# Head norms and variances: eleven Newton steps on DVE, or one power instruction on GpSimd

## The chip, the cores and the metric

The kernel runs on one core of one Trainium2 chip. Its time is the device time of one execution in microseconds (us). The core has engines that each run their own instruction stream in order and meet only through semaphores: PE (TensorE, matrix products), DVE (VectorE), ACT (ScalarE), POOL (GpSimd), and SP, which issues DMAs.

## The reference

The program is one transformer block on 8 sequences of 512 tokens of width 128. Each sequence (a batch below) is gated by its own six vectors, which come from a small product with a conditioning vector.

```python
h = layernorm(x) * (1 + ca) + sa                     # LN1, over 128 features
x = x + ga * attention(rmsnorm(h))                   # 16 heads of 64, softcap 50
h = layernorm(x) * (1 + cb) + sb                     # LN2
x = x + gb * moe(h)                                  # 16 experts of 64, top 4, and a shared MLP

# inside attention: each head of q and k is scaled to unit norm
norm = jnp.linalg.norm(x, axis=-1, keepdims=True)
normed = x / jnp.maximum(norm, 1e-12)
```

Three things need a power -1/2: the variance of LN1, the variance of LN2 (one number for each token), and the sums of squares of the heads of q and k. The mean square of the RMS norm needs it too: its root scales v. The kernel computes x ** -0.5 for all of them from a small tile of numbers, 128 partitions wide.

## The kernel before, in words

Tokens lie on the partitions: a batch of 512 tokens is 4 tiles of 128. Work goes in slots. A slot (b, h) handles head h of batch b on all engines; 16 slots are a batch, and the batches in the middle run in a hardware loop. In one slot

- PE multiplies k by q of the next head (`scores`), multiplies the probabilities by v for the head before (`values`), and projects q, k and v of heads that come 8 to 12 slots later;
- ACT applies tanh and exp to the scores (lines 480 and 489), and copies projections out of PSUM;
- POOL, in this order: squares q and k of a tile of tokens for slot h + 11 (`sq`, line 427), multiplies k by its gain (line 431), rounds the probabilities to 16 bits (`ph`, line 438, waits for ACT's exp), scales q and k of slot h + 7 by the inverse norms `hn` (line 457), and splits them in an upper and a lower half (`qks`, lines 462 and 466);
- DVE sums the squares (`ss`, line 990), finishes v (`Vl`, line 1001), computes the lower half of the probabilities (`pl`, line 1019, waits for `ph`), and divides the output by its row sum (lines 1030 and 1032).

In slots 6 to 14 the feed-forward part of the batch before runs beside this (`gate_up`, `gate`, `hidden`). It has one PSUM bank for its products, so that PE, ACT (line 572) and DVE (lines 1047 and 1053) take turns on it, twice in a slot. Routing is in slots 5 and 6 on DVE.

The norms come in groups of four heads. A group is 128 x 32 sums of squares. In the slots h = 0, 4, 8 and 12, DVE clamps the sums into `nx` (line 1103) and then calls `inverse_root` (lines 909 to 924), which makes a first guess with an integer shift and a subtraction, and refines it with three Newton rounds of three instructions: eleven small instructions, each of which waits for the one before. In h = 0 the tile is 36 wide, since the LN1 variances of the next batch are in it, and in h = 4 the mean squares of the RMS norm are. The steps are spread over the places p = 1 to 7 of a slot (`between`), or in h = 8 and 12 over that slot and the next one. The result is copied to `hn` (line 1115), on which POOL waits one slot later. LN2's variances go through eleven steps of their own in slot 3, 128 x 4. Then `standardize` (line 939) scales the tokens: LN1 in slot 1, LN2 at the end of slot 3.

Nothing reorders instructions: the order on an engine is the order in which the code is written, and a wait holds everything behind it on that engine.

Of the kernel before, what the change touches and what calls it, by code (L numbers as in the profile page):

```python
# [33 lines left out]
P = 128  # L34
# [6 lines left out]
GH = 4  # L41
# [21 lines left out]
VEC_STEPS = 147  # L63
# [3 lines left out]
def block_kernel(nc, x, wqkv, wo, wg, wu, wd, wr, gq, gk, nw, ebias, cT, wmod, out):  # L67
    ctx = ExitStack()
    with ctx:
# [43 lines left out]
        hn = sb("hn", [P, NW])  # L113
# [5 lines left out]
        ny = sb("ny", [P, NW + 2 * NT])  # L119
        nt_ = sb("nt_", [P, NW + 2 * NT])  # L120
# [68 lines left out]
        with nc.Block() as block:  # L189
# [13 lines left out]
            def _(pool):  # L203
# [3 lines left out]
                pool.memset(ones[:], 1.0).then_inc(built, 1)  # L207
                pool.memset(eq[:, :, :, 0:E], 0.0).then_inc(built, 1)
                pool.memset(cT_sb[:], 0.0).then_inc(built, 1)
                pool.memset(Vh[:, :, :, DH:DH + 1], 1.0).then_inc(built, 1)  # L210
                pool.wait_ge(built, 7)
# [4 lines left out]
                pool.wait_ge(built, 9)  # L216
                for r in range(2):
                    v = spread0.rearrange("p (e i) -> p e i", i=I_MOE)
                    pool.affine_select(out=v, in_=v, compare_op=ALU.not_equal, fill=1.0,
                                       base=-E * r, pattern=[[-1, E], [0, I_MOE]],  # L220
                                       channel_multiplier=1).then_inc(built, 1)
                    pool.wait_ge(built, 10 + r)
# [6 lines left out]
            def _(dve):  # L229
# [7 lines left out]
                dve.wait_ge(built, 12)  # L237
# [43 lines left out]
        ms_rdy = sem("ms_rdy")  # L281
        rV_rdy = sem("rV_rdy")
# [104 lines left out]
        with nc.Block() as block:  # L387
# [25 lines left out]
            def _(pool):  # L413
                def slot(b, h):
# [36 lines left out]
                    if live(b, h, 7):  # L451

                        par, t, a = ((h + 7) // GH) % 2, (h + 7) % NT, s + 7
                        pool.wait_ge(hn_rdy, (GROUPS * b + (h + 7) // GH) + 1)
# [5 lines left out]
                        if live(b, h, 5):  # L460
# [7 lines left out]
                                                qks[:, (h + 7) % 2, :, 0, :], ALU.subtract).then_inc(qlo_rdy, 1)  # L468
                run(pool, slot)
# [414 lines left out]
            def _(dve):  # L884
# [24 lines left out]
                def inverse_root(cols, steps):  # L909


                    X, Y, T = nx[:, cols], ny[:, cols], nt_[:, cols]
                    for k in steps:
                        v = settled()
                        if k == 0:
                            done(v.tensor_single_scalar(T.bitcast(I32), X.bitcast(I32), 1, ALU.arith_shift_right))
                        elif k == 1:
                            done(v.tensor_scalar(Y.bitcast(I32), T.bitcast(I32), -1.0, MAGIC, ALU.mult, ALU.add))
                        elif k % 3 == 2:
                            done(v.scalar_tensor_tensor(T, Y, -0.5, Y, ALU.mult, ALU.mult))  # L920
                        elif k % 3 == 0:
                            done(v.tensor_tensor(T, T, X, ALU.mult))
                        else:
                            done(v.scalar_tensor_tensor(Y, T, 1.5, Y, ALU.add, ALU.mult))

# [3 lines left out]
                def moments(src, cols):  # L929
# [6 lines left out]
                    done(settled().tensor_scalar(nx[:, cols], mv[:, :, 1], LN_EPS, None, ALU.add))  # L936

                def standardize(src, cols, t, ready):
                    V.tensor_scalar(xh[:, t, :], src[:, t, :], mv[:, t, 0:1], ny[:, cols][:, t:t + 1],
                                    ALU.subtract, ALU.mult).then_inc(ready, 1)  # L940
# [145 lines left out]
                def between(b, h, p):  # L1086
# [7 lines left out]
                    if norms or tokens:  # L1094


                        cols = slice(0 if norms else NW, NW + NT if tokens else NW)
                        if p == 1 and h == 0:
                            settled()
                        if p == 1 and norms:  # L1100
                            par = ((h + 8) // GH) % 2
                            dve.wait_ge(ss_rdy, HEADS * b + h + 8 + GH)
                            done(settled().tensor_tensor(nx[:, 0:NW].rearrange("p (t n) -> p t n", n=2 * GH),
                                                         ss[:, par], clamp[:].unsqueeze(2).to_broadcast((P, NT, 2 * GH)), ALU.max))
                        if h in (0, 4):
                            inverse_root(cols, ((), (0, 1, 2), (3, 4, 5), (6,), (7,), (8,), (9,), (10,))[p])
                        else:

                            inverse_root(cols, ((), (0, 1, 2), (3, 4, 5), (6,), (7,), (), (), ())[p])
                    if h in (9, 13) and p == 1 and live(b, h, 7):  # L1110
                        inverse_root(slice(0, NW), (8, 9, 10))
# [25 lines left out]
                def ahead(b, h, p):  # L1137

                    if h == 1 and p in (0, 1, 2, 3):
                        if p == 0:  # L1140
                            done(settled().tensor_copy(modA[:],
# [14 lines left out]
                    if h == 8 and p == 0:  # L1156
# [3 lines left out]
                        V.tensor_copy(rV[:], ny[:, LN1]).then_inc(rV_rdy, 1)  # L1160

                def behind(b, h, p):
# [6 lines left out]
                    if h == 3:  # L1169
# [8 lines left out]
                        places = ((), (0, 1), (2, 3), (), (4,), (5, 6, 7), (8, 9), ())  # L1178
                        inverse_root(LN2, places[p])
                        if p == 7:  # L1180
                            inverse_root(LN2, (10,))
                            settled()
# [135 lines left out]
```

## Time and profile before

| What | us |
|---|---|
| median of 3 runs | 1410.51 (1410.26 to 1415.96) |
| span of the profiled execution | 1408.9 |
| median less that span | 1.6 |
| DVE busy | 1156.9 (82% of the span) |
| PE busy | 1053.4 (75%) |
| POOL busy | 990.1 (70%) |
| ACT busy | 859.5 (61%) |

The profiled execution's own time is its span and the little around it; 1.6 us is what separates the span from the median of the runs, and it is used for both. No engine is busy all the time. In such a kernel one looks at what each engine stands waiting for, and then at a stretch of the timeline, to see who is late. One batch in the middle, from `pl` of slot 3 to `pl` of slot 3 a batch later, is 164.70 us.

### The profile page before, as it was taken

To read this page: it belongs to the slowest core of one execution; us is meant where nothing else is said; L and a number is where in the kernel's file an instruction comes from. 1 tells how busy PE (TensorE), PEld (TensorE's weight loads), DVE (VectorE), ACT (ScalarE), POOL (GpSimd) and SP (SyncE) were. 2 spreads that over 40 slices of the span, in tenths; PEclk is the share of its full clock that TensorE was granted. 3 is DMA by queue.
4 is the path that set the end of the run, shared out by engine and by line. 5 is a ranking of instruction groups with operands and counts; after the bars stand their busy time and mean duration, and the time that the engine had idled before them with its cause. 6 is when DMAs were issued, how large, how long until landed. Compare 5 with 4: busy or idle time off the path is not lost. (4 is left out here: it accounts for less than half of the span.)

```text
span 1408.9 us, 29317 instructions
## 1 busy us (share of the span) xinstructions
PE 1053.4 (75%) x10662; PEld 745.3 (53%) x10662; DVE 1156.9 (82%) x2125; ACT 859.5 (61%) x1172; POOL 990.1 (70%) x773
## 2 busy tenths in 40 slices
PE   3567778578786887778786778868877688777867
PEld 2444455466555664556554565546645466455544
DVE  5877789998789878998879987998879888688656
ACT  1477886556765766667656667657655576566621
POOL 2687888758986778778777688867778667775210
PEclk9989999889998999999998999989988899889988
DMA  4010001000010001000010000100010000000000
GB/s 166 5 34 16 16 17 31 16 1 17 16 39 16 17 12 30 16 16 17 17 40 16 2 16 19 39 16 17 3 30 16 16 16 17 19 13 16 16 16 7
DMA packets 19675, 30.43 MB, mean 22 GB/s; under 512 B 2112, under 2 KB 14400, under 8 KB 19392
## 3 DMA queue, kind: packets, MB, share of 16 engines
q1 hardware_dynamic: 19520, 28.40, 7.3%
q8 instruction: 92, 1.51, 0.5%
q14 instruction: 63, 0.52, 0.1%
HBM read 9.52 MB, written 2.10 MB: 8 GB/s over the span
## 5 line engine op out<-in xcount | busy, mean ns | idle before, releaser
L438 POOL TENSOR_SCALAR ph<-pr 128x2048 f16<-128x2048 f32 x128 | 248.2, 1939 | 260.1 <-ACT pr L489 259.8
L1019 DVE TENSOR_TENSOR pl<-pr,ph 128x2048 f16<-128x2048 f32 x128 | 316.7, 2474 | 4.2 <-POOL ph L438 4.2
L489 ACT ACTIVATE pr<-pr 128x1024 f32<-128x1024 f32 x256 | 270.4, 1057 | 0.0
L480 ACT ACTIVATE pr<-S 128x1024 f32<-128x1024 f32 x256 | 261.3, 1024 | 4.5 <-DVE pl L1019 4.5
L628 PE MATMUL O<-Vh,ph 128*128 128x65 f16 x2048 | 224.0, 203 | 3.3 <-DVE O_sb L1032 3.3
L629 PE MATMUL O<-Vl,ph 128*128 128x64 f16 x2048 | 223.0, 201 | 0.0
L630 PE MATMUL O<-Vh,pl 128*128 128x65 f16 x2048 | 222.7, 202 | 0.0
L466 POOL TENSOR_TENSOR qks<-qk,qks 128x512 f16<-128x512 f32 x128 | 210.2, 1642 | 10.7
L613 PE MATMUL S<-QK 128*128 128x512 f16 x512 | 206.9, 404 | 1.7 <-DMA KS<-QK 1.7
L614 PE MATMUL S<-QK,KS 128*128 128x512 f16 x512 | 204.3, 399 | 0.0
L628 PEld LDWEIGHTS O<-Vh,ph 128*128 128x128 f16 x2048 | 199.9, 103 | 7.8 <-DVE pl L1019 4.3
L629 PEld LDWEIGHTS O<-Vl,ph 128*128 128x128 f16 x2048 | 201.3, 104 | 4.8 <-issue 1.4
L499 ACT ACTIVATE QK<-M 128x1024 f16<-128x1024 f16 x128 | 130.9, 1023 | 118.1 <-PE M L647 115.7
L630 PEld LDWEIGHTS O<-Vh,pl 128*128 128x128 f16 x2048 | 200.7, 103 | 0.0
L457 POOL TENSOR_TENSOR qk<-qk,hn 128x512 f32<-128x512 f32 x128 | 140.1, 1095 | 13.8 <-DVE hn L1115 13.3
L462 POOL TENSOR_SCALAR qks<-qk 128x512 f16<-128x512 f32 x128 | 130.3, 1018 | 25.3 <-POOL qk L457 19.4
L427 POOL TENSOR_TENSOR sq<-qk 128x512 f32<-128x512 f32 x101 | 135.9, 1345 | 9.8 <-DVE ss L990 9.8
L572 ACT ACTIVATE xh<-M 128x256 f32<-128x256 f32 x126 | 48.4, 384 | 150.8 <-PE M L592 145.5
L647 PE MATMUL M<-ident,qks 128*128 128x128 f16 x1024 | 83.8, 228 | 65.8 <-DVE Vl L1001 52.4
L990 DVE TENSOR_REDUCE ss<-sq 128x8 f32<-128x512 f32 x128 | 87.0, 680 | 55.0 <-POOL sq L427 52.4
L431 POOL TENSOR_TENSOR qk<-qk,gam 128x256 f32<-128x256 f32 x128 | 110.3, 862 | 22.5 <-ACT sq L513 7.4
L647 PEld LDWEIGHTS M<-ident,qks 128*128 128x128 f16 x1024 | 67.5, 103 | 85.9 <-issue 56.4
(202 smaller groups left out, 2475.4 us busy)
## 6 DMA issues: line engine op xcount, KB each, us to landing
KS<-QK SPq DMA_DIRECT2D x64, 256.0 KB, 3.6
x_in<-in_x SPq DMA_DIRECT2D x8, 256.0 KB, 2.9
x<-in_x SPq DMA_DIRECT2D x8, 256.0 KB, 3.5
out<-hb SPq DMA_DIRECT2D x8, 256.0 KB, 2.6
pr<-in_wqkv SPq DMA_DIRECT2D x1, 1536.0 KB, 7.0
OT<-in_wg SPq DMA_DIRECT2D x1, 576.0 KB, 10.9
OT<-in_wu SPq DMA_DIRECT2D x1, 576.0 KB, 11.8
wd_sb<-in_wd SPq DMA_DIRECT2D x1, 576.0 KB, 12.8
```

The source lines that it names most:

```text
L438: nc.gpsimd.tensor_scalar(ph[:, h % 2].rearrange("p a q -> p (a q)"), pr[:, h % 2].rearrange("p a q -> p (a q)"), 1.0, 0.0, ALU.mult, ALU. ...
L457: nc.gpsimd.tensor_tensor(v, v, hn[:, t * 2 * GH:(t + 1) * 2 * GH].unsqueeze(2) .to_broadcast((P, 2 * GH, DH)), ALU.mult).then_inc(qn_d, 1)
L466: nc.gpsimd.tensor_tensor(qks[:, (h + 7) % 2, :, 1, :], qk[:, par, t].rearrange("p r (h d) -> p (r h) d", d=DH), qks[:, (h + 7) % 2, :, 0, ...
L480: nc.scalar.activation(pr[:, k, 2 * u:2 * u + 2, :], S[u][:], ACT.Tanh, scale=QSCALE * QSCALE / SOFTCLAMP).then_inc(tanh_d, 1)
L489: nc.scalar.activation(half, half, ACT.Exp, scale=SOFTCLAMP * DH ** -0.5).then_inc(exp_d, 1)
L613: mm(S[u][:, a, :], QK[:, 1, r, ks], QK[:, 0, r, :], start=True, stop=False)
L614: last = mm(S[u][:, a, :], KS[:, r, ks], QK[:, 0, r, :], start=False, stop=True)
L628: mm(o, ph[:, k % 2, t, qs], Vh[:, t, k, :], start=(t == 0), stop=False)
L629: mm(o[:, 0:DH], ph[:, k % 2, t, qs], Vl[:, t, k, :], start=False, stop=False)
L630: last = mm(o, pl[:, k % 2, t, qs], Vh[:, t, k, :], start=False, stop=(t == NT - 1))
L647: last = nc.tensor.transpose(T16[:, n, :], qks[:, (h + 5) % 2, n].rearrange("p a d -> p (a d)"), ident16[:])
L1019: V.tensor_tensor(pl[:, h % 2], pr[:, h % 2], ph[:, h % 2], ALU.subtract).then_inc(plo_rdy, 1)
```

## The change

GpSimd gets one instruction for a group: `hn = nx ** half`, where `half` is a tile filled with -0.5. It stands at the end of POOL's slots 0, 4, 8 and 12 (a new function `powers`), and for LN2 at the end of slot 3. DVE keeps the clamp, the variances and the mean squares, and signals them. `inverse_root`, its tiles `ny` and `nt_`, and the copy into `hn` are gone. POOL's scaling of q and k reads the same `hn`, so for it the wait is on an instruction of its own engine. `standardize` on DVE now reads `hn` and waits for POOL.

```diff
+                    powers(b, h)
+
+                def powers(b, h):
+
+                    norms = h % GH == 0 and live(b, h, 8)
+                    tokens = h in (0, 4) and batch(b + 1)
+                    if norms or tokens:
+                        cols = slice(0 if norms else NW, NW + NT if tokens else NW)
+                        hold(pool, nx_rdy, GROUPS * b + GROUPS + h // GH + 1)
+                        nc.gpsimd.tensor_tensor(hn[:, cols], nx[:, cols], half[:, cols], ALU.pow).then_inc(hn_rdy, 1)
+                    if h == 3 and batch(b - 1):
+                        pool.wait_ge(n2_rdy, b)
+                        nc.gpsimd.tensor_tensor(hn[:, NW + NT:], nx[:, NW + NT:], half[:, NW + NT:],
+                                                ALU.pow).then_inc(n2_pow, 1)
...
-                        if p == 1 and norms:
+                    if (norms or tokens) and p == 1:
+
+                        if norms:
                             par = ((h + 8) // GH) % 2
                             dve.wait_ge(ss_rdy, HEADS * b + h + 8 + GH)
-                            done(settled().tensor_tensor(nx[:, 0:NW].rearrange("p (t n) -> p t n", n=2 * GH),
-                                                         ss[:, par], clamp[:].unsqueeze(2).to_broadcast((P, NT, 2 * GH)), ALU.max))
-                        if h in (0, 4):
-                            inverse_root(cols, ((), (0, 1, 2), (3, 4, 5), (6,), (7,), (8,), (9,), (10,))[p])
+                            hold(dve, hn_rdy, GROUPS * b + GROUPS + h // GH)
+                            settled().tensor_tensor(nx[:, 0:NW].rearrange("p (t n) -> p t n", n=2 * GH),
+                                                    ss[:, par], clamp[:].unsqueeze(2).to_broadcast((P, NT, 2 * GH)),
+                                                    ALU.max).then_inc(nx_rdy, 1)
...
-                    if norms and h in (0, 4) and p == 7 or h in (9, 13) and live(b, h, 7) and p == 2:
-                        if live(b, h - h % GH, 7):
-                            dve.wait_ge(qn_d, HEADS * b + h - h % GH + 8)
-                        settled().tensor_copy(hn[:], ny[:, 0:NW]).then_inc(hn_rdy, 1)
...
                     if h == 1 and p in (0, 1, 2, 3):
                         if p == 0:
+                            dve.wait_ge(hn_rdy, GROUPS * b + GROUPS + 1)
...
-                        places = ((), (0, 1), (2, 3), (), (4,), (5, 6, 7), (8, 9), ())
-                        inverse_root(LN2, places[p])
                         if p == 7:
-                            inverse_root(LN2, (10,))
-                            settled()
+                            dve.wait_ge(n2_pow, b)
```

The first place is DVE in the loop, slot 8: the sum of the squares, the clamp, the steps, and then the second turn of the feed-forward part (the two instructions that read `M`). Before:

```order
L990 TENSOR_REDUCE ss<-sq 128x8
L1103 TENSOR_TENSOR nx<-ss,clamp 128x32
L916 TENSOR_SCALAR nt_<-nx 128x32
L918 TENSOR_SCALAR ny<-nt_ 128x32
L920 SCALAR_TENSOR_TENSOR nt_<-ny 128x32
L922 TENSOR_TENSOR nt_<-nt_,nx 128x32
L924 SCALAR_TENSOR_TENSOR ny<-nt_,ny 128x32
L920 SCALAR_TENSOR_TENSOR nt_<-ny 128x32
L1047 SCALAR_TENSOR_TENSOR xh<-xh,M 128x256
L1053 SCALAR_TENSOR_TENSOR hb<-xh,M 128x256
L922 TENSOR_TENSOR nt_<-nt_,nx 128x32
L1001 SCALAR_TENSOR_TENSOR Vl<-M,rV,Vh 128x256
```

The same place in the changed kernel, whose line numbers differ by a few:

```order
L992 TENSOR_REDUCE ss<-sq 128x8 [waits sq_d]
L1102 TENSOR_TENSOR nx<-ss,clamp 128x32 [waits hn_rdy,vec]
L1049 SCALAR_TENSOR_TENSOR xh<-xh,M 128x256 [waits gu_rd,th_d]
L1055 SCALAR_TENSOR_TENSOR hb<-xh,M 128x256 [waits vec]
L1003 SCALAR_TENSOR_TENSOR Vl<-M,rV,Vh 128x256 [waits v_ev]
```

Six steps have gone from between the clamp and the feed-forward turn, and the five others from behind it and from slot 9.

The second place is POOL at the end of slot 8 and the start of slot 9, in the changed kernel: rounding, scaling, the two halves, the power, and then the squares and the gain of slot 9.

```order
L439 TENSOR_SCALAR ph<-pr 128x2048 [waits exp_d,o_ps]
L458 TENSOR_TENSOR qk<-qk,hn 128x512 [waits kg_d,hn_rdy]
L463 TENSOR_SCALAR qks<-qk 128x8x64 [waits qn_d,t_ps]
L467 TENSOR_TENSOR qks<-qk,qks 128x8x64 [waits qhi_d]
L479 TENSOR_TENSOR hn<-nx,half 128x32 [waits nx_rdy]
L428 TENSOR_TENSOR sq<-qk 128x512 [waits qk_ev,ss_rdy]
L432 TENSOR_TENSOR qk<-qk,gam 128x256 [waits sq_d]
```

Only the power is new there; all that POOL does for slot 9 stands behind it.

The third place is DVE in slot 3, in the changed kernel, from the lower half of the probabilities to LN2's scaling:

```order
L1021 TENSOR_TENSOR pl<-pr,ph 128x2048 [waits phi_d]
L1032 RECIPROCAL rd<-O 128x4 [waits ot_ps,o_rdy,o_ps]
L1034 TENSOR_TENSOR O_sb<-O,rd 128x4x64 [waits vec]
L941 TENSOR_SCALAR xh<-x,mv,hn 128x128 [waits n2_pow]
L941 TENSOR_SCALAR xh<-x,mv,hn 128x128 x3
```

The scaling now waits for POOL's power, and no step of DVE's own stands ahead of it.

## Rows read from the trace of the kernel before

**Rows 1.** The page's first part: busy us, share of the span, instructions
```profile
PE 1053.4 (75%) x10662; PEld 745.3 (53%) x10662; DVE 1156.9 (82%) x2125; ACT 859.5 (61%) x1172; POOL 990.1 (70%) x773
```

**Rows 2.** Waits, whole span: who waited for whom, total us, times, longest
```profile
POOL ph L438 <- ACT pr L489: 259.8, 64, 9.5
ACT xh L572 <- PE M L592: 145.5, 78, 7.4
...
PE M L798 <- DVE hb L1053: 63.7, 49, 5.5
```

**Rows 3.** Groups by line, DVE, the eleven steps and the copy: busy, mean ns
```profile
L920 DVE SCALAR_TENSOR_TENSOR nt_<-ny 128x32 f32<-128x32 f32 (+2 forms) x126 | 73.6, 584 | 3.0
...
L922 DVE TENSOR_TENSOR nt_<-nt_,nx 128x32 f32<-128x32 f32 (+2 forms) x126 | 51.0, 405 | 3.7
...
L924 DVE SCALAR_TENSOR_TENSOR ny<-nt_,ny 128x32 f32<-128x32 f32 (+2 forms) x126 | 41.6, 330 | 2.2
...
L916 DVE TENSOR_SCALAR nt_<-nx 128x32 int32<-128x32 int32 (+2 forms) x42 | 33.2, 790 | 1.2
L918 DVE TENSOR_SCALAR ny<-nt_ 128x32 int32<-128x32 int32 (+2 forms) x42 | 26.1, 620 | 1.5
...
L1115 DVE COPY hn<-ny 128x32 f32<-128x32 f32 x32 | 12.8, 399 | 2.6 <-DVE ny L924 0.6
```

**Rows 4.** Timeline of DVE, slots 1, 3 and 7 to 9: start us, duration us
```profile
718.17 0.34 DVE L939 TENSOR_SCALAR xh<-x_in,mv,ny 128x128 f32<-128x128 f32 x1
...
753.20 2.27 DVE L939 TENSOR_SCALAR xh<-x,mv,ny 128x128 f32<-128x128 f32 x4
...
791.56 2.52 DVE L1019 TENSOR_TENSOR pl<-pr,ph 128x2048 f16<-128x2048 f32 x1
...
797.29 0.18 DVE L918 TENSOR_SCALAR ny<-nt_ 128x32 int32<-128x32 int32 x1
797.51 1.89 DVE L920 SCALAR_TENSOR_TENSOR nt_<-ny 128x32 f32<-128x32 f32 x1
...
804.08 2.38 DVE L1019 TENSOR_TENSOR pl<-pr,ph 128x2048 f16<-128x2048 f32 x1
...
812.58 2.29 DVE L1019 TENSOR_TENSOR pl<-pr,ph 128x2048 f16<-128x2048 f32 x1
```

**Rows 5.** Timeline of POOL in the same batch, idle time before in brackets
```profile
711.69 1.20 POOL L466 TENSOR_TENSOR qks<-qk,qks 128x512 f16<-128x512 f32 x1
...
722.32 1.90 POOL L438 TENSOR_SCALAR ph<-pr 128x2048 f16<-128x2048 f32 x1 [7.63 <-ACT pr L489]
...
745.31 3.15 POOL L466 TENSOR_TENSOR qks<-qk,qks 128x512 f16<-128x512 f32 x1
...
763.96 1.90 POOL L438 TENSOR_SCALAR ph<-pr 128x2048 f16<-128x2048 f32 x1 [5.84 <-ACT pr L489]
...
797.46 1.90 POOL L438 TENSOR_SCALAR ph<-pr 128x2048 f16<-128x2048 f32 x1 [1.67 <-ACT pr L489]
...
807.94 1.90 POOL L438 TENSOR_SCALAR ph<-pr 128x2048 f16<-128x2048 f32 x1 [3.62 <-ACT pr L489]
810.62 1.04 POOL L457 TENSOR_TENSOR qk<-qk,hn 128x512 f32<-128x512 f32 x1 [0.79 <-DVE hn L1115]
...
815.85 1.04 POOL L427 TENSOR_TENSOR sq<-qk 128x512 f32<-128x512 f32 x1
816.97 0.74 POOL L431 TENSOR_TENSOR qk<-qk,gam 128x256 f32<-128x256 f32 x1
...
848.56 1.90 POOL L438 TENSOR_SCALAR ph<-pr 128x2048 f16<-128x2048 f32 x1 [6.26 <-ACT pr L489]
```

**Rows 6.** Timeline of DVE, last batch, slots 7 and 8, without norms
```profile
1290.39 2.44 DVE L1019 TENSOR_TENSOR pl<-pr,ph 128x2048 f16<-128x2048 f32 x1
1298.59 2.56 DVE L1019 TENSOR_TENSOR pl<-pr,ph 128x2048 f16<-128x2048 f32 x1
```

**Rows 7.** One batch by engine: us, PE, PEld, DVE, ACT, POOL busy (instructions), clock
```profile
745.15:909.85 164.70, 130.95 (x1341) 93.64 (x1342) 144.61 (x262) 105.99 (x144) 126.88 (x100) 0.90 0.07 19
```

More of the change, by code:

```diff
@@ L62 @@
 FFN0 = 6
-VEC_STEPS = 147
+VEC_STEPS = 87
 MAGIC = 1597463007.0
@@ L112, in block_kernel @@
         aux = sb("aux", [P, SEQ])
-        hn = sb("hn", [P, NW])
+        hn = sb("hn", [P, NW + 2 * NT])
+        half = sb("half", [P, NW + 2 * NT])
         rV = sb("rV", [P, NT])
@@ L207, in _ @@
                 pool.memset(ones[:], 1.0).then_inc(built, 1)
+                pool.memset(half[:], -0.5).then_inc(built, 1)
                 pool.memset(eq[:, :, :, 0:E], 0.0).then_inc(built, 1)
@@ L210, in _ @@
                 pool.memset(Vh[:, :, :, DH:DH + 1], 1.0).then_inc(built, 1)
-                pool.wait_ge(built, 7)
+                pool.wait_ge(built, 8)
                 pool.affine_select(out=ident[:], in_=ident[:], compare_op=ALU.not_equal, fill=1.0,
@@ L215, in _ @@
                 pool.memset(spread0, 0.0).then_inc(built, 1)
-                pool.wait_ge(built, 9)
+                pool.wait_ge(built, 10)
                 for r in range(2):
@@ L221, in _ @@
                                        channel_multiplier=1).then_inc(built, 1)
-                    pool.wait_ge(built, 10 + r)
+                    pool.wait_ge(built, 11 + r)
                 pool.affine_select(out=lt[:], in_=lt[:], compare_op=ALU.is_ge, fill=0.0,
@@ L235, in done @@
                     dve.wait_ge(vec0, n[0])
-                dve.wait_ge(built, 12)
+                dve.wait_ge(built, 13)
                 done(nc.vector.tensor_copy(ident16[:], ident[:]))
@@ L281, in block_kernel @@
         ms_rdy = sem("ms_rdy")
+        nx_rdy, n2_rdy, n2_pow = sem("nx_rdy"), sem("n2_rdy"), sem("n2_pow")
         rV_rdy = sem("rV_rdy")
@@ L907, in segment @@
                         at[0], at[1] = at[0] + at[1], 0
[L909 to L924, printed above, removed]
                 LN1 = slice(NW, NW + NT)
@@ L935, in moments @@
                         done(V.bn_aggr(mv[:, t, :], st[:, t, :]))
-                    done(settled().tensor_scalar(nx[:, cols], mv[:, :, 1], LN_EPS, None, ALU.add))
+                    variance = settled().tensor_scalar(nx[:, cols], mv[:, :, 1], LN_EPS, None, ALU.add)
+                    if cols == LN2:
+                        variance.then_inc(n2_rdy, 1)
+                    else:
+                        done(variance)
                 def standardize(src, cols, t, ready):
-                    V.tensor_scalar(xh[:, t, :], src[:, t, :], mv[:, t, 0:1], ny[:, cols][:, t:t + 1],
+                    V.tensor_scalar(xh[:, t, :], src[:, t, :], mv[:, t, 0:1], hn[:, cols][:, t:t + 1],
                                     ALU.subtract, ALU.mult).then_inc(ready, 1)
@@ L1159, in ahead @@
                         done(V.tensor_scalar(clamp[:], nx[:, LN1], NORM_MIN * NORM_MIN, None, ALU.mult))
-                        V.tensor_copy(rV[:], ny[:, LN1]).then_inc(rV_rdy, 1)
+                        dve.wait_ge(hn_rdy, GROUPS * b + GROUPS + 2)
+                        V.tensor_copy(rV[:], hn[:, LN1]).then_inc(rV_rdy, 1)
                 def behind(b, h, p):
```

13 lines of the change are left out of this document (3 added, 10 removed).

## The prediction

> **What bounds the kernel now.** I read the busy times first, then the waits, then the timelines of DVE and POOL over one batch. The busy times show no engine full: DVE 82%, POOL 70%, PE 75% [rows 1]. The waits show a ring. POOL stands 259.8 us for ACT's exp; ACT stands 145.5 us for PE's feed-forward products; and PE, for its next product in the same bank, stands 63.7 us for DVE to have read the last one [rows 2]. So the last link is DVE: when it is late with a feed-forward turn, PE, ACT and POOL all stand. What makes it late is seen in slot 8. From `pl` of slot 7 to `pl` of slot 8 it is 804.08 - 791.56 = 12.5 us, and the next slot takes 8.5 [rows 4]. In between lie the Newton steps, and POOL then stands 3.62 us for exp and 0.79 us for `hn` in slot 9 [rows 5]. In the last batch, where slot 8 has no norms, the same distance is 8.2 us [rows 6] (it also lacks projections, so it is a lower mark, not the new slot time).
>
> The steps are dearer than their size. One takes 0.18 us when nothing is in its way, and 1.89 us when it is issued at 797.51 [rows 4]: it ends as POOL's rounding, which ran from 797.46 for 1.90 us, ends [rows 5]. DVE steps whose tiles are all in SBUF wait out POOL's instruction.
>
> **What goes.** The five lines of the steps and the copy are 73.6 + 51.0 + 41.6 + 33.2 + 26.1 + 12.8 = 238.3 us of DVE [rows 3]. There are 42 chains and 32 copies. In a middle batch, 144.61 us of DVE in 164.70 [rows 7], it is 4 norm groups and one LN2 chain. DVE then has more air than any other engine, and is no longer what is late. But 238 us is not the gain: POOL works 126.88 us in those 164.70 [rows 7], so 37.8 us of a batch is all that could go before POOL is full, and the new work goes to POOL.
>
> **What comes.** Each batch gets four power instructions of 32 or 36 elements a partition (price X each) and one of 4 (price X'). No power is in the trace, so I bound it. Simple two-input instructions of POOL take 1.04 us for 512 elements and 0.74 us for 256 [rows 5], so about 0.44 us is fixed and 1.2 ns an element. The lower end is a power at the price of a product: 0.44 + 0.04 = 0.48 us. The upper end is one pass for each of the eleven things DVE now does: 11 x 0.48 = 5.3 us, and X' = 11 x 0.44 = 4.9 us. A power is a logarithm, a product and an exponential, tens of arithmetic operations, but in one instruction, so that the fixed part is paid once: 36 elements at 1.2 ns an operation and some 30 operations is 1.3 us, plus 0.44. I take X = 1.8 us, which lies nearer the lower row, and X' = 0.44 + 4 x 30 x 1.2 ns = 0.6 us. The 30 is my estimate and the weakest number here. Below nothing it can't go.
>
> Against this stands the Trainium skill, GPSIMD Engine Reference, section Engine selection: elementwise work with two inputs is about twice as slow on GpSimd as on VectorE. If the power were done with the arithmetic of the steps, that rule makes it twice the undisturbed chain; this is the third case below, priced from rows alone. No run here shows a power.
>
> **The sum, place by place**, in one batch, as the standing time of POOL that the steps cause less what the power puts there:
>
> - Slot 8 to 9: POOL stood 3.62 + 0.79 = 4.4 us [rows 5]. The power stands ahead of the squares of slot 9, so it comes off: 4.4 - X. Late next is POOL itself.
> - Slot 12 to 13: POOL stood 6.26 us [rows 5]: 6.3 - X.
> - Slot 0 to 1: POOL stood 7.63 us [rows 5], but here DVE must now wait. `standardize` began at 718.17 [rows 4]. POOL's last piece of slot 0 ended at 711.69 + 1.20 = 712.9 [rows 5], and with `pl` now earlier it will be held by it some 2.3 us (the length of an undisturbed `pl`, 2.29 [rows 4]), so the power starts at 715.2 and the chain gains 718.2 - 715.2 = 3.0, less X. What stands behind DVE's wait is LN1's scaling, the squares' sum and the output of the batch before.
> - Slot 3 to 4: LN2's scaling began at 753.20 [rows 4]; POOL's last piece of slot 3 ends at 745.31 + 3.15 = 748.5 [rows 5], so it gains 4.7 - X'. Behind that wait are LN2's transposes, the logits and exp of slot 4. The power of slot 4 itself falls in the 5.84 us that POOL stands ahead of slot 5 [rows 5] and costs nothing as long as X is under that.
>
> Together 18.4 - 3X - X' = 18.4 - 5.4 - 0.6 = 12.4 us a batch. I take 85% of it, 10.5 us, since ACT and PE have their own order and a few of these microseconds will turn up as other waits. The six middle batches give 63 us. Batch 0 (no feed-forward part), the last one (two groups only) and the start give together about one batch more, 10.5. So 1408.9 - 73.5 = 1335.4 for the profiled span, and with the 1.6 us around it 1337 us, against the median of 1410.51.
>
> Two edits cost nothing: the new fill of `half` stands among POOL's other fills at the start, under the first loads; and DVE's wait ahead of the clamp is for a power four slots old.
>
> **The rivals.**
>
> 1. The power is a cheap one, near 0.48 us. Then 18.4 - 1.4 - 0.5 = 16.5 a batch, times 7 is 115 at most: 1295 us. For it: POOL's rate an element is high. Against: it has to do far more for each.
> 2. The power costs twice DVE's arithmetic: 11 x 0.18 = 2.0 us [rows 4], doubled 4.0, for both widths, since the fixed part rules. Then 18.4 - 12 - 4 = 2.4 a batch, 85% and 7 batches: 14 us, so 1396 us.
> 3. Slower: POOL works the power out nearly element by element, at twice the upper end, 10 us a group and 1.1 us (4/36 of it) for LN2. POOL has that in its own stream in slots 0, 4, 8 and 12, ahead of the squares and the rounding on which DVE and PE wait. 18.4 - 30 - 1.1 = -12.7, and slot 4's power overflows its cover by 10 - 5.8 = 4.2: 17 us a batch longer, times 7 is 119: 1530 us. It decides from 3X + X' = 18.4, about X = 5.9 us with a short X', or 4.6 with both equal. For it: nothing in the trace excludes it. Against: POOL's other instructions all run at vector rate.
> 4. DVE is relieved, but the loop stays: PE, ACT and the single bank keep POOL waiting, so that the standing time only changes its name. 1405 us. Against it: the slots next to the long ones take 8.5 us with the same feed-forward turns [rows 4], and 8.2 without steps [rows 6].
>
> **Chances.** The forecast 0.46, rival 1 0.15, rival 2 0.15, rival 3 0.16, rival 4 0.08. A measurement of this kernel tells about 0.5%, 7 us, from no change. So faster 0.46 + 0.15 + 0.15 = 0.76, the same 0.08, slower 0.16. The range reaches below rival 1 to 1285, and up past the upper bound of the row price, 18.4 - 15.9 - 4.9 = -2.4 a batch or 17 us more, 1427, to 1430. It leaves out most of rival 3 and a little at the low end. The likeliest case's own range, X from 1 to 3 us, is 1315 to 1365.
>
> **What the changed profile would show.** The power as one group of POOL, about 32 of 36 or 32 elements near 1.8 us and fewer of 4 near 0.6; above 5 us the forecast is wrong. DVE busy near 1156.9 - 238.3 = 919 us. From `pl` of slot 7 to slot 8 about 9 us, and likewise for slots 11 to 12. POOL's wait for ACT's exp down by a third or more, and in its place new waits of DVE for POOL: `xh` for `hn` in slot 1, about 2 us each, and less in slot 3. If instead ACT's wait for PE stays near 145 us, rival 4 holds. If the clock that PE is granted falls in slots 3 to 6, where PE would stand longer for DVE, part of the gain goes back; I count nothing for it.

## The result and the profile after

The changed kernel takes 1480.92 us (median of 4 runs, 1478.15 to 1484.06), the kernel before, run beside it, 1413.24 us (1410.26 to 1416.32). The ratio is 1.047 with a 95% interval of 1.0438 to 1.0501. So it is 4.7% slower. The prediction was 1337 us and faster, and the time lies outside its range.

The first row is the page's busy times after. Then come waits of the whole span, in the columns of [rows 2], and last two waits of the kernel before that [rows 2] does not have.

```profile
PE 1077.5 (73%) x10662; PEld 767.8 (52%) x10662; DVE 981.9 (66%) x1631; ACT 857.9 (58%) x1172; POOL 1225.1 (83%) x816
...
ACT OT L570 <- PE M L614: 160.7, 47, 9.1
DVE ss L992 <- POOL sq L428: 159.2, 52, 7.6
ACT xh L587 <- PE M L607: 125.1, 84, 6.9
POOL ph L439 <- ACT pr L504: 122.3, 38, 6.9
...
PE M L813 <- DVE hb L1055: 76.6, 49, 6.0
...
DVE modA L1134 <- POOL hn L479: 49.6, 8, 7.8
...
DVE xh L941 <- POOL hn L482: 23.9, 8, 3.5
```

```profile
ACT OT L555 <- PE M L599: 54.9, 49, 6.5
...
DVE ss L990 <- POOL sq L427: 52.4, 39, 2.9
```

DVE went from 1156.9 us busy to 981.9, and POOL from 990.1 to 1225.1 [rows 1]. POOL's wait for exp fell from 259.8 us to 122.3 [rows 2]. What is new stands on DVE. It waits 159.2 us for the squares of POOL (`ss` for `sq`; 52.4 us before), 49.6 us ahead of LN1's scaling, 23.9 us ahead of LN2's. ACT still waits 125.1 us for the feed-forward products, and PE, for its next product in that bank, waits 76.6 us for DVE where it waited 63.7 [rows 2]. The largest wait of ACT is another one: it stands 160.7 us for PE ahead of `OT`, the copy of the transposed attention output, where it stood 54.9. DVE has less to do, and it now stands for POOL, and PE and ACT behind it.

The powers themselves, grouped by line and shape (times executed, total busy us, mean ns of one):

```profile
L479 POOL TENSOR_TENSOR hn<-nx,half 128x32 f32<-128x32 f32 x18 | 103.9, 5772 | 0.1
L479 POOL TENSOR_TENSOR hn<-nx,half 128x36 f32<-128x36 f32 x14 | 102.2, 7299 | 0.0
...
L482 POOL TENSOR_TENSOR hn<-nx,half 128x4 f32<-128x4 f32 x8 | 8.1, 1010 | 16.3 <-DVE nx L934 16.3
```

The forecast was 1.8 us for a group and 0.6 for LN2. They are 5.8 us (32 columns) and 7.3 (36) on the mean, and 1.01. Of the 32 powers of groups, 11 were issued while DVE's `pl` ran, and these took 7.5 or 8.2 us; the other 21 took 5.4 or 6.1. Now one batch around slot 4. First POOL's timeline (start us, duration us), with the power of slot 4 and further down that of slot 8:

```profile
629.47 8.18 POOL L479 TENSOR_TENSOR hn<-nx,half 128x36 f32<-128x36 f32 x1
637.61 1.04 POOL L428 TENSOR_TENSOR sq<-qk 128x512 f32<-128x512 f32 x1
...
639.42 1.90 POOL L439 TENSOR_SCALAR ph<-pr 128x2048 f16<-128x2048 f32 x1
...
679.85 5.44 POOL L479 TENSOR_TENSOR hn<-nx,half 128x32 f32<-128x32 f32 x1
685.25 1.05 POOL L428 TENSOR_TENSOR sq<-qk 128x512 f32<-128x512 f32 x1
...
687.07 1.89 POOL L439 TENSOR_SCALAR ph<-pr 128x2048 f16<-128x2048 f32 x1
```

And DVE's timeline over the same time, with idle time in brackets:

```profile
629.12 2.53 DVE L1021 TENSOR_TENSOR pl<-pr,ph 128x2048 f16<-128x2048 f32 x1
...
632.12 0.42 DVE L1179 TENSOR_SCALAR hj<-aux 128x512 int32<-128x512 int32 x1
632.45 0.19 DVE L1202 TENSOR_SCALAR ex<-ex 128x64 f32<-128x64 f32 x1
638.68 0.69 DVE L992 TENSOR_REDUCE ss<-sq 128x8 f32<-128x512 f32 x1 [6.04 <-POOL sq L428]
...
646.72 2.28 DVE L1021 TENSOR_TENSOR pl<-pr,ph 128x2048 f16<-128x2048 f32 x1
...
667.02 2.90 DVE L1021 TENSOR_TENSOR pl<-pr,ph 128x2048 f16<-128x2048 f32 x1
676.24 2.63 DVE L1021 TENSOR_TENSOR pl<-pr,ph 128x2048 f16<-128x2048 f32 x1
...
686.33 0.69 DVE L992 TENSOR_REDUCE ss<-sq 128x8 f32<-128x512 f32 x1 [6.11 <-POOL sq L428]
686.93 0.41 DVE L1049 SCALAR_TENSOR_TENSOR xh<-xh,M 128x256 f32<-128x256 f32 x1
...
689.19 2.92 DVE L1021 TENSOR_TENSOR pl<-pr,ph 128x2048 f16<-128x2048 f32 x1
```

From slot 7 to slot 8 DVE is free of the steps, and the distance is 676.24 - 667.02 = 9.2 us, as forecast (12.5 before, [rows 4]). Then the power begins at 679.85, and DVE, in order, stands 6.11 us at the sum of squares of slot 9. Behind it stands a feed-forward turn (`xh` at 686.93), so PE stands with it, and ACT for PE:

```profile
692.03 0.60 ACT L570 ACTIVATE OT<-M 128x512 f32<-128x512 f32 x1 [8.15 <-PE M L614]
```

Slot 8 to 9 takes 12.9 us, where it took 8.5. In slot 4 the power takes 8.18 us, and the next `pl` comes 646.72 - 629.12 = 17.6 us later.

The last view is one batch, from `pl` of slot 3 to that of the next batch, with the columns of [rows 7]:

```profile
616.20:792.22 176.02, 131.02 (x1338) 93.93 (x1338) 120.61 (x203) 105.21 (x144) 157.31 (x104) 0.88 0.07 18
```

DVE has 24 us less work in it, POOL 30.4 us more, and the batch takes 176.0 us instead of 164.7.

### The profile page after: what moved, and what is told of

It reads as the page before. It is cut to its first block and busy times, and to the rows that moved or that the text cites. A ratio compares the mean times of both kernels' runs of the same rounds, so it can differ in the third digit from the quotient of the medians.

```text
span 1477.1 us, 28679 instructions
## 1 busy us (share of the span) xinstructions
PE 1077.5 (73%) x10662; PEld 767.8 (52%) x10662; DVE 981.9 (66%) x1631; ACT 857.9 (58%) x1172; POOL 1225.1 (83%) x816
## 5 line engine op out<-in xcount | busy, mean ns | idle before, releaser
L1021 DVE TENSOR_TENSOR pl<-pr,ph 128x2048 f16<-128x2048 f32 x128 | 340.5, 2660 | 29.4 <-POOL ph L439 29.4
L439 POOL TENSOR_SCALAR ph<-pr 128x2048 f16<-128x2048 f32 x128 | 245.0, 1914 | 122.3 <-ACT pr L504 122.3
L643 PE MATMUL O<-Vh,ph 128*128 128x65 f16 x2048 | 232.3, 206 | 3.3 <-DVE O_sb L1034 3.3
L644 PE MATMUL O<-Vl,ph 128*128 128x64 f16 x2048 | 231.1, 204 | 0.0
L645 PE MATMUL O<-Vh,pl 128*128 128x65 f16 x2048 | 230.8, 205 | 0.0
L479 POOL TENSOR_TENSOR hn<-nx,half 128x32 f32<-128x32 f32 (+2 forms) x34 | 208.7, 6139 | 11.5 <-DVEq L1107 11.4
L467 POOL TENSOR_TENSOR qks<-qk,qks 128x512 f16<-128x512 f32 x128 | 199.6, 1560 | 10.7
L992 DVE TENSOR_REDUCE ss<-sq 128x8 f32<-128x512 f32 x128 | 87.1, 680 | 163.9 <-POOL sq L428 159.2
L463 POOL TENSOR_SCALAR qks<-qk 128x512 f16<-128x512 f32 x128 | 169.0, 1320 | 24.7 <-POOL qk L458 18.8
L458 POOL TENSOR_TENSOR qk<-qk,hn 128x512 f32<-128x512 f32 x128 | 150.1, 1173 | 0.0
L570 ACT ACTIVATE OT<-M 128x512 f32<-128x512 f32 x64 | 38.2, 597 | 160.7 <-PE M L614 160.7
L428 POOL TENSOR_TENSOR sq<-qk 128x512 f32<-128x512 f32 x101 | 123.3, 1221 | 3.2 <-DVE ss L992 3.2
L587 ACT ACTIVATE xh<-M 128x256 f32<-128x256 f32 x126 | 48.3, 384 | 129.3 <-PE M L607 125.1
## 6 DMA issues: line engine op xcount, KB each, us to landing
OT<-in_wg SPq DMA_DIRECT2D x1, 576.0 KB, 11.3
wd_sb<-in_wd SPq DMA_DIRECT2D x1, 576.0 KB, 13.2
```

Source lines behind the costliest of these rows:

```text
L439: nc.gpsimd.tensor_scalar(ph[:, h % 2].rearrange("p a q -> p (a q)"), pr[:, h % 2].rearrange("p a q -> p (a q)"), 1.0, 0.0, ALU.mult, ALU. ...
L463: nc.gpsimd.tensor_scalar(qks[:, (h + 7) % 2, :, 0, :], qk[:, par, t].rearrange("p r (h d) -> p (r h) d", d=DH), 1.0, 0.0, ALU.mult, ALU.a ...
L467: nc.gpsimd.tensor_tensor(qks[:, (h + 7) % 2, :, 1, :], qk[:, par, t].rearrange("p r (h d) -> p (r h) d", d=DH), qks[:, (h + 7) % 2, :, 0, ...
L479: nc.gpsimd.tensor_tensor(hn[:, cols], nx[:, cols], half[:, cols], ALU.pow).then_inc(hn_rdy, 1)
L643: mm(o, ph[:, k % 2, t, qs], Vh[:, t, k, :], start=(t == 0), stop=False)
L644: mm(o[:, 0:DH], ph[:, k % 2, t, qs], Vl[:, t, k, :], start=False, stop=False)
```

## The experiments

Each was timed beside the kernel before; a ratio is this kernel over that one. All start from the changed kernel unless it is said otherwise.

**1. The power replaced by a product.** Everything stays where it is, and only the operation is another one, in LN2's instruction too (only the groups' line is shown). This kernel leaves out the inverse root.

```diff
-nc.gpsimd.tensor_tensor(hn[:, cols], nx[:, cols], half[:, cols], ALU.pow)
+nc.gpsimd.tensor_tensor(hn[:, cols], nx[:, cols], half[:, cols], ALU.mult)
```

> The changed kernel with a product in place of each power: the same instructions, order and waits, but the instruction is short (its output is then not the inverse root, so norms and variances are wrong numbers). Theory A, the power's own length (5.43 us for 32 columns, 6.13 for 36, 1.01 for 4) is what turned the gain into a loss: about 0.45 us each, and the sum of the prediction at that price, 16.5 us a batch, so 1295 to 1320 us. Rival B, the handover between DVE and GpSimd (two more waits across engines a group) or a loop held by PE and ACT eats the gain: 1390 us or more.

Measured: 1313.29 us, ratio 0.929 (0.9259 to 0.932). The 34 instructions of line 479 (32 groups and 2 of four columns at the start) together take 25.5 us instead of 208.7. The 32 columns, and waits of this kernel:

```profile
L479 POOL TENSOR_TENSOR hn<-nx,half 128x32 f32<-128x32 f32 x18 | 8.6, 480 | 0.2 <-DVE nx L1102 0.2
...
POOL ph L439 <- ACT pr L504: 123.8, 37, 9.3
DVE ss L992 <- POOL sq L428: 76.1, 54, 2.7
...
DVE modA L1134 <- POOL hn L479: 11.3, 8, 2.0
```

So removing the steps and handing over through POOL gives 7.1%, and the power's length alone costs all of that and 4.7% more: 168 us between the two kernels, for 183 us more in these instructions of POOL (POOL's busy time as a whole differs by 174). A product that does not begin while `pl` runs takes 0.25 us; the mean of 0.48 comes from two of the 18, which take 2.3. The new wait for squares and the wait ahead of LN1's scaling shrink from 159.2 to 76.1 and from 49.6 to 11.3 us. PE's wait for DVE at the feed-forward bank is 24.0 us (76.6 after, 63.7 before). POOL's wait for exp is 123.8 us, much as with the power (122.3): it fell because DVE's steps went, not because of the power.

**2. The power behind the squares and the gain of the next slot.** DVE's sums then no longer wait for it; the rounding `ph` does.

```diff
                                                 ALU.mult).then_inc(kg_d, 1)
+                    if h % GH == 1:
+                        powers(b, h - 1)
                     if live(b, h):
...
-                    powers(b, h)
+                    second(b, h)
```

> The changed kernel with each group's power moved from the end of slots 0, 4, 8, 12 to slots 1, 5, 9, 13, behind the squares and the gain and ahead of the rounding of probabilities, where GpSimd stood 3.6 to 7.6 us in the kernel before. LN2's stays. Theory C, the place matters: at the end of a slot the power stands ahead of the squares, DVE waits for those in order, and GpSimd's later idle time covers nothing; behind them it is covered: 1350 to 1400 us. Rival D, only the length matters, since GpSimd is full either way: 1465 to 1481 us.

Measured: 1489.59 us, ratio 1.0539 (1.0504 to 1.0575), above both expectations; theory C falls. Its waits, in the same columns:

```profile
DVE pl L1025 <- POOL ph L441: 94.3, 30, 6.8
DVE ss L996 <- POOL sq L428: 70.2, 55, 3.1
DVE modA L1138 <- POOL hn L481: 62.9, 8, 9.2
```

The wait for the squares is back near the product's value (70.2 and 76.1 us), and instead DVE waits 94.3 us for `ph` (29.4 after) and longer in slot 1. In a middle batch slot 4 to 5 fell from 17.6 to 12.3 us, but slot 5 to 6 rose from 12.0 to 15.0, 6 to 7 from 8.3 or 9.9 to 12.1, and 0 to 1 from 14.6 or 15.5 to 18.4. A better place for one reader is a worse one for the next. The undisturbed length of the power shows here: 6127 ns on the mean for the 36 columns.

**3. Only LN2's four columns on POOL.** The kernel before, with LN2's variances raised by POOL at the end of slot 3 and its eleven DVE steps of slot 3 removed.

```diff
+                    if h == 3 and batch(b - 1):
+                        pool.wait_ge(n2_rdy, b)
+                        nc.gpsimd.tensor_tensor(hl[:], nx[:, NW + NT:], half[:], ALU.pow).then_inc(n2_pow, 1)
...
-                        inverse_root(LN2, places[p])
                         if p == 7:
-                            inverse_root(LN2, (10,))
-                            settled()
+                            dve.wait_ge(n2_pow, b)
```

> The kernel before with one part of the change alone: LN2's variances (4 columns) are raised by GpSimd at the end of slot 3, all else stays on DVE. The trace of the changed kernel has that power at 1.01 us. Theory A and C alike: the chain to LN2's scaling gains 4.7 - 1.0 = 3.7 us a batch, 7 batches, 1385 us. Rival B, the handover eats it: 1405 to 1415 us.

Measured: 1402.82 us, ratio 0.9931 (0.99 to 0.9961), clear of no change but nearer the rival than the 1385 of the theories. That is 9.9 us or 1.4 a batch, where the prediction's term for this place was 4.7 - 0.6 = 4.1 (3.5 with the 85%). DVE's timeline at LN2's scaling:

```profile
746.63 4.73 DVE L951 TENSOR_SCALAR xh<-x,mv,hl 128x128 f32<-128x128 f32 x4 [3.51 <-POOL hl L475]
```

DVE stands 3.51 us for a power of 1.01 us, since POOL reaches it only at the end of its slot.

**4. The product in slot 4 only.** The other three groups and LN2 keep the power. It asks whether slot 4's power was covered. This kernel leaves out the inverse root of one group in four and of the mean squares.

```diff
-... half[:, cols], ALU.pow)
+... half[:, cols], ALU.mult if h == 4 else ALU.pow)
```

> The changed kernel with a product in place of the power in slot 4 alone (norms of one group of heads in four and the mean squares are then wrong numbers). The prediction held that slot 4's power is covered by 5.84 us in which GpSimd stood anyway: then 0.3 to 2.3 us a batch come back, 1465 to 1480 us. Theory C: it is covered by nothing, since DVE's sum of squares waits behind it, and 6 to 7.5 us a batch come back: 1430 to 1440 us.

Measured: 1443.54 us, ratio 1.0214 (1.018 to 1.0247), close to theory C (1430 to 1440) and far from covered (1465 to 1480). It is 37.4 us less than the changed kernel: over the seven batches by which the prediction counts, 5.3 us each. For that POOL's instruction in slot 4 became 5.9 us shorter (8.18 to 2.31, since here too it begins while `pl` runs). The power of slot 4, costed at nothing, was paid for almost in full. DVE's `pl` of slots 4 and 5:

```profile
613.81 2.53 DVE L1021 TENSOR_TENSOR pl<-pr,ph 128x2048 f16<-128x2048 f32 x1
...
624.98 2.28 DVE L1021 TENSOR_TENSOR pl<-pr,ph 128x2048 f16<-128x2048 f32 x1
```

Slot 4 to 5 takes 11.2 us, where the changed kernel takes 17.6.

**5. LN2's power earlier.** As experiment 3, but right behind `ph` in slot 3 and not at its end.

```diff
+                    if h == 3 and batch(b - 1):
+                        pool.wait_ge(n2_rdy, b)
+                        nc.gpsimd.tensor_tensor(hl[:], nx[:, NW + NT:], half[:], ALU.pow).then_inc(n2_pow, 1)
                     if h == 5 and batch(b - 1):
```

> LN2's power alone on GpSimd, as in the run e3_ln2 (which gained 10 us of the 26 expected), but placed right behind the rounding of probabilities of slot 3, ahead of the scaling of q and k. Theory E: in e3_ln2 DVE stood about 3 us a batch for a power that had to wait for the lower half of q and k, itself held off by pl; now it is ready when DVE comes: 20 us less, about 1382 us. Rival F: what LN2's chain gains is lost again in slots 4 and 5, where the routing sets the pace: 1400 us, no change.

Measured: 1402.05 us, ratio 0.9908 (0.9891 to 0.9925), the same as experiment 3 within the intervals, as the rival F expected. DVE's timeline in slots 3 and 4:

```profile
742.33 2.21 DVE L951 TENSOR_SCALAR xh<-x,mv,hl 128x128 f32<-128x128 f32 x4 [0.36 <-POOL hl L453]
746.59 0.69 DVE L1002 TENSOR_REDUCE ss<-sq 128x8 f32<-128x512 f32 x1 [2.05 <-POOL sq L431]
...
747.54 1.76 DVE L923 TENSOR_SCALAR nt_<-nx 128x36 int32<-128x36 int32 x1
749.34 0.97 DVE L925 TENSOR_SCALAR ny<-nt_ 128x36 int32<-128x36 int32 x1
...
754.24 2.28 DVE L1031 TENSOR_TENSOR pl<-pr,ph 128x2048 f16<-128x2048 f32 x1
```

The wait ahead of LN2's scaling is 0.36 us instead of 3.51, and the scaling starts 3.2 us earlier after `pl` of slot 2 than in experiment 3. But the power, now issued while `pl` runs, takes 3.06 us instead of 1.01, POOL's squares come 2.05 us after DVE wants them, and the next steps meet POOL's instructions (1.76 and 0.97 us for what takes 0.18 alone, [rows 4]). `pl` of slot 4 starts 22.8 us after `pl` of slot 2, against 23.9 and, before the change, 24.1. In this place most of what the steps gave back came up as other waits.

**6. The power in four pieces.** Eight columns in each slot, behind the gain and ahead of `ph`, so that no slot holds a lump; LN1's and the RMS norm's columns have a power of their own.

```diff
+                    piece(b, h)
                     if live(b, h):
...
+                def piece(b, h):
+                    if live(b, h, 7):
+                        a, t, buf = HEADS * b + h + 7, (h + 7) % NT, ((h + 7) // GH) % 2
+                        hold(pool, nx_rdy, GROUPS * b + (h + 7) // GH + 1)
+                        nc.gpsimd.tensor_tensor(hn[:, 8 * t:8 * t + 8], nq[:, buf, 8 * t:8 * t + 8],
+                                                half[:, 0:8], ALU.pow).then_inc(hp_rdy, 1)
```

> The changed kernel with each group's power cut into four of 8 columns, one in each of the next four slots, behind the gain and ahead of the rounding, each just ahead of the scaling that needs it; token columns and LN2 have powers of 4 columns at the end of slots 0, 4, 3. Each piece costs 0.3 + 8 x 0.16 = 1.6 us by the lengths measured, so that GpSimd has 134.7 + 25.6 + 3 = 163 us of work in a batch. Theory G, it is lumps of 5 to 8 us that hurt, and spread they fill GpSimd's idle time: about 164 us a batch, 1405 to 1425 us. Rival D, every microsecond on GpSimd costs 0.83 wherever it stands, as the step from e1_mult (1313) to the changed kernel (1481) says: 1470 to 1500 us.

Measured: 1459.02 us, ratio 1.0311 (1.0293 to 1.0328), 22 us better than the lumps and between the two expectations. Its pieces, and the wait behind them:

```profile
L481 POOL TENSOR_TENSOR hn<-nq,half 128x8 f32<-128x8 f32 x128 | 222.1, 1735 | 0.0
...
DVE pl L1031 <- POOL ph L443: 166.7, 93, 3.5
```

POOL is busy 1271.1 us, 87% of the span, and from slot 9 to slot 15 `pl` follows `pl` at an even 10.2 us. Here POOL itself sets the pace: a stretch of 170 us has 159.1 us of it. Spreading takes the lump out, but the power's work does not fit.

**7. LN1's columns first.** In slot 0 the four columns of LN1 get a power of their own ahead of the 32 of the norms, so that DVE's scaling in slot 1 does not wait for all 36.

```diff
+                        if norms and h == 0 and tokens:
+                            nc.gpsimd.tensor_tensor(hn[:, NW:NW + NT], nx[:, NW:NW + NT], half[:, NW:NW + NT],
+                                                    ALU.pow).then_inc(t1_pow, 1)
+                            cols = slice(0, NW)
...
-                            dve.wait_ge(hn_rdy, GROUPS * b + GROUPS + 1)
+                                dve.wait_ge(t1_pow, b + 1)
```

> The changed kernel with LN1's four variances raised in an instruction of their own ahead of the group's 32 in slot 0, so that DVE's wait for them in slot 1 (49.6 us in all, 6.2 each) falls to about 1 us each. Theory H: DVE then stands for the squares of slot 1 instead, which stand behind the group's power on GpSimd, and nothing is gained: 1475 to 1485 us. Rival: that wait is itself a cause, 4 us a batch come back: 1450 us.

Measured: 1465.46 us, ratio 1.0363 (1.0338 to 1.0388). The 15 us against the changed kernel are 2.2 a batch, more than theory H and half of what the rival gave. The wait in slot 1 falls from 49.6 to 15.4 us, and part of it comes back as the wait for the squares:

```profile
DVE ss L997 <- POOL sq L429: 190.7, 60, 7.6
...
DVE modA L1142 <- POOL hn L481: 15.4, 7, 2.7
```

**8. The power on half of the columns.** 16 columns of each group by the power, the rest by a product: about half of the length. This kernel leaves out the inverse roots of the rest.

```diff
+                        lo = slice(0, 16) if norms else cols
+                        if norms:
+                            hi = slice(16, cols.stop)
+                            nc.gpsimd.tensor_tensor(hn[:, hi], nx[:, hi], half[:, hi], ALU.mult).then_inc(hi_rdy, 1)
+                        nc.gpsimd.tensor_tensor(hn[:, lo], nx[:, lo], half[:, lo], ALU.pow).then_inc(hn_rdy, 1)
```

> The changed kernel with the power on 16 columns of each group and a product on the other columns (those norms, and the token columns, are then wrong numbers). The power's length should be 0.3 + 16 x 0.16 = 2.9 us if it goes by columns. Theory A: the time goes by the length, 30 us for each microsecond between e1_mult (0.26 us, 1313) and the changed kernel (5.8 us, 1481), so 1395 to 1405 us, and the change would break even near 3.4 us. Rival: there is a knee, below which GpSimd's idle time hides it: about 1340 us.

Measured: 1391.67 us, ratio 0.9828 (0.981 to 0.9846), a little below theory A (1395 to 1405) and far from the knee at 1340.

```profile
L485 POOL TENSOR_TENSOR hn<-nx,half 128x16 f32<-128x16 f32 x32 | 93.1, 2909 | 0.0
...
L484 POOL TENSOR_TENSOR hn<-nx,half 128x20 f32<-128x20 f32 x14 | 15.5, 1109 | 0.0
...
L484 POOL TENSOR_TENSOR hn<-nx,half 128x16 f32<-128x16 f32 x18 | 8.1, 449 | 0.1
```

With experiment 1 and the changed kernel this gives three points. POOL's time for a group (all its instructions that write `hn` for the 32 groups, over 32, with what `pl` adds to them) is 24.5 / 32 = 0.77 us, 116.7 / 32 = 3.65 us and 206.1 / 32 = 6.44 us; the ratios are 0.929, 0.9828 and 1.047. From the first to the second a microsecond of power costs 1413 x 0.0538 / 2.88 = 26 us of the kernel, from the second to the third 1413 x 0.0642 / 2.79 = 33 us. Over 32 groups that is 0.8 and 1.0 us for each microsecond. So between these points there is no free part that an idle POOL would swallow. The ratio is 1 at 3.65 + 0.0172 / 0.0230 = 4.4 us.

**9. Another engine.** ScalarE takes the square root of each group (slots 1, 5, 9 and 13, behind the second exp), DVE one reciprocal. LN2's four columns stay with POOL's power, behind `ph` in slot 3. LN1's scaling stands one place later. It computes the whole reference.

```diff
+                    if h % GH == 1:
...
+                            act.wait_ge(nx_rdy, GROUPS * b + GROUPS + h // GH + 1)
+                            nc.scalar.activation(rt[:, cols], nx[:, cols], ACT.Sqrt).then_inc(rt_rdy, 1)
...
+                            dve.wait_ge(rt_rdy, GROUPS * b + GROUPS + h // GH + 1)
+                            V.reciprocal(hn[:, cols], rt[:, cols]).then_inc(hn_rdy, 1)
...
-                    if h == 1 and p in (0, 1, 2, 3):
+                    if h == 1 and p in (1, 2, 3, 4):
```

> A third engine: ScalarE takes the square root of each group's norms (and LN1's and the mean squares), in slots 1, 5, 9, 13 behind its second exp, DVE takes the reciprocal there in one instruction, and GpSimd raises only LN2's four columns, behind its rounding in slot 3. DVE has no steps left, as in e1_mult (1313 us), and GpSimd only 1 us a batch more than in the kernel before. ScalarE pays the root and, if its tables for root and exp differ, a change of table and back. Theory A, what is lost is only the length of what stands in place of the steps: if both changes cost some 3 us a group on ScalarE, 61% busy, and go on the chain at 0.8, that is 12 us a batch: 1313 + 67 = 1380 us. Rival: ScalarE's order, on which GpSimd waits for exp, makes each of its microseconds count more than once, with two more waits across engines a group: 1420 us or more.

Measured: 1325.70 us, ratio 0.9406 (0.9366 to 0.9446), and so 5.9% faster than the kernel before and some 10% faster than the changed one. It is also far below both expectations. Its busy times, and ACT's timeline at one root:

```profile
PE 1041.7 (79%) x10662; PEld 728.5 (55%) x10662; DVE 987.9 (75%) x1665; ACT 942.7 (71%) x1268; POOL 1047.8 (79%) x782
...
602.94 1.05 ACT L496 ACTIVATE pr<-pr 128x1024 f32<-128x1024 f32 x1
604.01 1.28 ACT L517 ACT_TABLE_LOAD   x1
605.31 0.23 ACT L517 ACTIVATE rt<-nx 128x32 f32<-128x32 f32 x1
605.44 0.58 ACT L524 ACTIVATE qk<-M 128x512 f32<-128x512 f32 x1
606.04 1.28 ACT L588 ACT_TABLE_LOAD   x1
```

A root costs 0.23 us and two table loads of 1.28. All 62 loads of roots and of what follows them take 39.8 + 24.4 + 15.4 = 79.6 us on ACT, and ACT is busy 942.7 us instead of 857.9. The kernel is still only 12 us slower than experiment 1 (16 by the two ratios), in which the roots cost next to nothing. ACT, 61% busy before the change, had the room. The Trainium skill (ScalarE: Activation LUTs, section What ACT_TABLE_LOAD costs) gives about 1283 ns for a load and 1380 ns for a drain with it, 2.66 us for a switch. The load agrees with the trace (1.283 us). A drain is not seen: the exp ahead of the first load ends at 603.99 (602.94 + 1.05), the load starts at 604.01, and the root 0.02 us behind its end. So by the page's figure the two switches of a root are an estimated 5.3 us, and in the trace 2.6; the measurement decides.

## Why the prediction was wrong, point by point

**The structure of the sum was right, the size of X was not.** At the price of a product the prediction's sum is that of its rival 1, 18.4 - 1.4 - 0.5 = 16.5 a batch; with the 85% that the forecast took, it is 98 us over seven batches, and gives 1312 us. Experiment 1 measured 1313.29; the total agrees, the places do not (below). The step that failed is "X = 1.8 us", through the 30 operations that the text called its weakest number. Undisturbed, the power takes 5.4 us for 32 columns (5.44 at 679.85), 6.13 for 36 and 1.01 for 4: some 0.16 us for a column and 0.4 fixed. At the 1.2 ns an element that the prediction used, that is about 130 operations and not 30. X lies at and above the upper bound of 5.3 us. The bound was no bound, because it priced an unknown operation as eleven simple ones. That the value was chosen "nearer the lower row", with 0.48 and 5.3 us as ends, had no row behind it. The fixed part of 0.44 us, read from instructions of 256 and 512 columns, was too high as well: undisturbed products of 32 and 4 columns take 0.25 and 0.20 us. That moves the sum by little.

**"Costs nothing as long as X is under that", of slot 4, was the second error.** At the measured prices the prediction's own sum is 18.4 - 17.0 - 1.0 = 0.4, less the 8.18 - 5.84 = 2.3 us by which slot 4 runs over its cover: -1.9 a batch, or 1424 us. Measured were 1481, or 9.7 a batch above the kernel before, so 7.8 a batch are still missing. Experiment 4 puts slot 4 at 5.3 us a batch, not 2.3: that is 3.0 of them. Experiment 1 gained 14.2 a batch and not the full 16.5, which is 2.3 more. The powers of slots 0, 8 and 12 that began while `pl` ran add 1.2 (18.2 us for the three on the mean, not 17.0). Some 1.3 are left and were not taken apart, and no run shows that these parts simply add. The 5.84 us of idle time that POOL had ahead of slot 5's rounding [rows 5] did not hide it, because the power stands ahead of the squares and the idle time comes behind them. DVE waits 6.04 us for the squares (at 638.68), in order, with the routing of slot 5 behind it. Experiment 2 put the power behind the squares, directly ahead of that idle time, and it was not covered there either: the waiting came back at `ph` and in the next slots, so the place alone was not the cause. Experiment 8 says the same in another way: 0.8 to 1.0 us of time for each microsecond of power, over all 32 groups, where the prediction let three of four count and 85% of those, 0.64.

**Waits were longer than the instructions.** The same power takes 8.18 us in slot 4 and 6.13 in experiment 2, because DVE's `pl` (629.12, 2.53 us) is running when it is issued. That is 2.05 us more (2.0 to 2.1 in all 11 cases of the changed kernel), and the prediction had counted such a hold for the start of slot 0's power only. In slot 1 DVE waited 49.6 / 8 = 6.2 us a time, where "about 2 us each" stood. Experiment 7 puts what this wait costs at 2.2 us a batch.

**The places were not as even as the total.** From `pl` to `pl`, in one stretch from slot 7 of the fourth batch to slot 7 of the fifth, in us:

| slots | before | product (1) | after | prediction's gain at a product's price | gain found in (1) |
|---|---|---|---|---|---|
| 7 to 11 | 37.6 | 33.9 | 40.3 | 3.9 | 3.7 |
| 11 to 15 | 38.8 | 36.1 | 40.7 | 5.8 | 2.7 |
| 15 to 3 | 43.7 | 36.7 | 44.2 | 2.5 | 7.0 |
| 3 to 7 | 46.4 | 46.7 | 52.4 | 4.3 | -0.3 |
| sum | 166.6 | 153.5 | 177.5 | 16.5 | 13.2 |

The batches differ: over the five such stretches from the second batch on, the gains are on the mean 3.7, 3.1, 5.9 and 0.3 us, 13.0 together. Slot 8 came out as worked out. LN2's 4.7 us did not come where it was put, and experiments 3 and 5, with this part alone, gave 1.4 and 2.0 us a batch. The stretch around LN1 gave more than twice its term, and experiment 3 shows that part of this is LN2's: there 15 to 3 takes 39.3 us and 3 to 7 takes 47.8. Five of LN2's steps stand ahead of `pl` of slot 3, and slot 2 to 3 takes 7.5 us without them and 9.7 with them. The prediction counted only the way to the scaling behind that `pl`. So the total of experiment 1 was right partly by luck, since the errors of the places have opposite signs. After less product is 6.4, 4.6, 7.4 and 5.7 us: every one of the four powers is paid for at about its full length, slot 4's included.

**What was right.** DVE was what was late, and without its steps the same kernel is 7.1% faster; rival 4 falls. Its sign, ACT's wait for PE near 145 us, did not come either (125.1 after, 101.3 with the product). Slot 7 to 8 took 9.2 us (about 9 forecast). POOL's wait for exp fell by more than a third. DVE's busy time fell by 175 us and not by 238: `pl` alone went from 316.7 to 340.5 us, probably since POOL is now more often at work beside it. Of the rivals the third described the mechanism, a lump in POOL's own stream ahead of the squares and the rounding, but with 10 us and 1530 us; the kernel is already slower at 5.4 to 6.1. The change breaks even at 4.4 us by experiment 8, below that rival's deciding point of 4.6 to 5.9 us, which has slot 4 covered. Its chance of 0.16 was too small above all because X was thought small.

**The rule that spoke against the change.** Eleven undisturbed steps are 11 x 0.18 = 2.0 us [rows 4], and the power of 32 columns takes 5.44, so 2.7 times as long. The Trainium skill (GPSIMD Engine Reference, section Engine selection) has about twice for elementwise work with two inputs. The power is dearer than even that. As a price the rule was nearer than the prediction's own 1.8 us; but at its 4.0 us rival 2 still had the kernel faster, and experiment 8 has its point of breaking even above that, at 4.4.

**What stays open.** LN1's own share in the gain around it was not taken apart from LN2's. The mean granted clock was 0.882 after and 0.910 before (0.928 with the product): in these three it is lower where PE's busy share is lower (73, 75 and 79%), and none of the runs separates what it costs. A power between `ph` and the scaling of the next slot was not tried; experiment 6 makes it unlikely that it would win, since there POOL is at work for 159 of 170 us.

## What to carry to other kernels

An operation that no row shows wants its price measured before its place is argued: the sum of this case was about a microsecond from the run in which the price was known, partly by luck, and 144 us off where it was guessed. An in-order engine's idle time covers new work only if it lies between that work and the next instruction that another engine waits for; here idle time in the same slot, but behind it, covered nothing. Even work put directly ahead of the idle time is not free when another engine waits for the next instruction, as experiment 2 shows. And work of small, serial instructions can pay on the engine that has time at that point, even at a fixed cost such as a table load: here ScalarE, at 2.6 us of loads a group, beat both other engines.

## What the runs showed of the hardware

- The power on GpSimd: 1.01 us for 4 columns, 5.44 for 32, 6.13 for 36 (128 partitions, f32), while an undisturbed product of 32 columns takes 0.25 us and one of 4 takes 0.20.
- A running power does not hold DVE off. At 632.12 and 632.45 DVE's instructions take 0.42 and 0.19 us inside the 8.18 us of the power. In experiment 2 the routing's `scb` product, with two inputs in SBUF, falls inside the power in seven batches and takes 0.23 us each time; in the changed kernel at 639.86, beside POOL's rounding, it takes 1.53. Before, a step beside POOL's rounding took 1.89 us instead of 0.18 [rows 4]. So the prediction's sentence that such steps wait out POOL's instruction holds for the rounding and not for the power. In the other direction, a power issued while `pl` runs takes 2.05 us longer.
- A table load of ScalarE took 1.283 us on the mean, in all 62 cases, and the root behind it 0.23 us.
